# Cross-attention and a mixture of experts on one core: eight full pairs listed from the first four groups and computed ahead of the full list

**Trace summary.** One profiled execution on the slowest core, in us unless ns is written; L12 is line 12 of the kernel. 1 busy time (PEld: TensorE's weight loads), 2 busy tenths in 40 slices (PEclk: granted clock), 3 DMA queues, 4 the chain that ended last, 5 costly groups with the idle time before them and its releaser, 6 DMA issues.

```text
span 419.1 us, 9883 instructions
## 1 busy us (share of the span) xinstructions
PE 406.4 (97%) x3211; PEld 377.1 (90%) x3211; DVE 311.4 (74%) x690; ACT 287.4 (69%) x585; POOL 280.6 (67%) x271
## 2 busy tenths in 40 slices
PE   8999899989999999999999999999999999999993
PEld 3788676556999999999999999999999999999993
DVE  6579978985877677777777777867777777777772
ACT  2489876364767776767777676777676777777672
POOL 7007574647377667777776766776777777777775
PEclk9999969999999999999999999999999999999998
DMA  6948875654876777543433333343334343333333
GB/s 184 346 153 276 283 241 181 228 178 119 289 166 144 176 180 167 127 62 52 63 64 64 51 55 60 56 68 66 52 51 63 51 63 64 64 51 56 59 60 63
DMA packets 34625, 50.26 MB, mean 120 GB/s; under 512 B 3846, under 2 KB 26023, under 8 KB 34599
## 3 DMA queue, kind: packets, MB, share of 16 engines
q0 software_dynamic: 13440, 19.19, 27.4%
q1 hardware_dynamic: 19815, 29.84, 22.5%
q10 hardware_dynamic: 1344, 0.92, 0.7%
HBM read 32.24 MB, written 17.70 MB: 119 GB/s over the span
## 4 chain that ended last, share of the span: by engine, by line
PE 45%; POOL 24%; issue 16%; DVE 6%; DMA 3%; ACT 2%; POOLq 2%; SPq 0%; ACTq 0%; DVEq 0%
POOL out_rows L523 15%; PE GT L1269 11%; PE UP L1269 11%; PE Y L1297 10%; POOL xt L511 8%; PE W L1114 3%; PE S L1139 3%; PE O L1188 2%; PE XT L1259 2%; DMA xg<-in_x 2%; DVE xg L911 1%; DMA out_rows<-y,idx 1%; POOLq L60 1%; POOLq L540 1%; ACT ex L614 1%
## 5 line engine op out<-in xcount | busy, mean ns | idle before, releaser
L523 POOL DMA_INDIRECT out_rows<-y,idx x68 | 159.7, 2349 | 64.6 <-ACT y L685 51.1
L1057 DVE TENSOR_TENSOR gu<-raw,gu 128x1024 fp32r<-128x1024 f32 x70 | 85.8, 1226 | 62.7 <-ACT gu L661 58.4
L1269 PE MATMUL GT<-xtT,gu 128*128 128x256 f32 x828 | 113.4, 286 | 0.0
L1269 PE MATMUL UP<-xtT,gu 128*128 128x256 f32 x828 | 110.6, 283 | 0.0
L1269 PEld LDWEIGHTS UP<-xtT,gu 128*128 128x128 f32 x828 | 104.3, 192 | 0.0
L1269 PEld LDWEIGHTS GT<-xtT,gu 128*128 128x128 f32 x828 | 103.8, 191 | 0.1
L1297 PE MATMUL Y<-dn,hT 128*128 128x256 f32 x816 | 103.5, 283 | 0.0
L1297 PEld LDWEIGHTS Y<-dn,hT 128*128 128x128 f32 x816 | 100.4, 192 | 0.0
L511 POOL DMA_INDIRECT xt<-xn_rows,idx x74 | 75.2, 1017 | 27.4 <-issue 22.2
L661 ACT CAST gu<-raw 128x1024 fp32r x68 | 70.8, 1042 | 30.7 <-PE UP L1269 29.4
L1078 DVE TENSOR_TENSOR hid<-hid,UP 128x512 f32<-128x512 f32 x68 | 46.5, 684 | 9.7 <-PE UP L1269 9.7
(11 more groups left out here) (172 smaller groups left out, 396.8 us busy)
## 6 DMA issues: line engine op xcount, KB each, us to landing
raw<-in_weights SPq DMA_DIRECT2D x32, 384.0 KB
xn_rows<-pay SPq DMA_DIRECT2D x8, 528.0 KB, 3.4
xTg<-in_xT SPq DMA_DIRECT2D x8, 512.0 KB, 4.4
xg<-in_x SPq DMA_DIRECT2D x8, 512.0 KB, 6.2
out_rows<-xg SPq DMA_DIRECT2D x8, 512.0 KB, 4.1
xt<-xn_rows,idx POOLq DMA_INDIRECT x74
out_rows<-y,idx POOLq DMA_INDIRECT x68
kr<-in_ctx_rows SPq DMA_DIRECT2D x1, 308.0 KB
```

The source lines that it names most:

```text
L523: gp.indirect_dma_start(out=out, out_offset=bass.IndirectOffsetOnAxis(ap=idx[:, 2 * j + t:2 * j + t + 1], axis=0), in_=y[:, j % 2, t, :], ...
L1057: return tt(out=out, in0=whole, in1=high.bitcast(F32), op=ALU.subtract)
L1269: last = mm(bank[:, h * PT:(h + 1) * PT], gu[:, pw, q, c, w, h * P:(h + 1) * P], xtT[:, b, px, c], start=(h == 0 and c == 0 and n == 0), s ...
```

**Timings so far.**

| | us |
|---|---|
| median of 3 runs | 417.91 (417.90 to 418.08) |
| span of the profiled execution | 419.1 |
| PE busy in it | 406.4 (97%) |
| DVE busy | 311.4 (74%) |
| ACT busy | 287.4 (69%) |
| POOL busy | 280.6 (67%) |
| PE matmuls to gate and up (L1269) | 113.4 + 110.6 |
| PE matmuls to Y (L1297) | 103.5 |

**Reference program.**

```python
x = x + tanh(g_xattn) * attention(layernorm(x), ctx, ctx)      # x 4 x 1024 x 256, ctx 4 x 77 x 256
xf = layernorm(x).reshape(4096, 256)
routing = softmax(xf @ router_w.T)                             # 8 experts
top_w, top_i = top_k(routing, 2)
top_w = top_w / sum(top_w)
# for each token and each of its two experts e, hidden width 512:
h = silu(xf @ w_gate[e].T) * (xf @ w_up[e].T)
x = x + tanh(g_ffn) * sum over the two of top_w * (h @ w_down[e].T)
```

**Patch.** After group 3 the expert counts are taken, and eight full pairs are chosen from the tokens of groups 0 to 3. Their list is a matmul of 32 units in group 5, decoded there; their first gather is issued at the head of group 6, and TensorE transposes its rows before the attention of group 7. ScalarE and VectorE split pair 0's weights in groups 6 and 7. The counts and ranks of the last group, and then the list of all other pairs, are made behind pairs 0 to 5; one key per choice takes the place of the start of each expert, and the code is multiplied into `at_tile`, no longer into `at_low`. Weights of experts 0 to 2 are loaded three parts a group. ScalarE's share of the last group's rows is gone; tiles lie elsewhere in SBUF.

```diff
+EACH = 3
+EARLY = GROUPS // 2
+EU = EARLY * CU
+FULL = 8
+ETILES, LTILES = 2 * FULL, TILES - 2 * FULL
+KEY = N // P
...
         def each_pair(eng, turn):
-            with eng.Fori(0, LEAST // XR) as i:
+            carried = None
+            for j in range(FULL):
+                carried = turn(j, j % XR, j // XR, carried)
+            with eng.Fori(FULL // XR, LEAST // XR) as i:
...
# SyncE
                 if k >= GROUPS // 2:
-                    e, part = divmod(PARTS // 2 * (k - GROUPS // 2), PARTS)
-                    load_weights(e, range(part, part + PARTS // 2))
+                    for ahead in range(EACH):
+                        e, part = divmod(EACH * (k - GROUPS // 2) + ahead, PARTS)
+                        load_weights(e, range(part, part + 1))
...
# GpSimd
             for k in range(GROUPS):
+                if k == GROUPS - 2:
+                    pool.wait_ge(early_idx_ready, 1)
+                    for r in range(2):
+                        pool.wait_ge(xn_stored[r], 16 * EARLY // 2)
+                    for t in range(2):
+                        gather(0, t)
+                if k == GROUPS - 1:
+                    for j in range(1, AHEAD):
+                        for t in range(2):
+                            gather(j, t)
                 routed(k)
                 normed_rows(k)
                 weighed(k)
...
             def pair_out(j):
+                if j + AHEAD == FULL:
+                    pool.wait_ge(idx_ready, 1)
+                    pool.wait_ge(pads_stored, 16)
+                    for r in range(2):
+                        pool.wait_ge(xn_stored[r], 16 * GROUPS // 2)
+                        pool.wait_ge(x2_stored[r], 16 * GROUPS // 2)
+                    pool.wait_ge(tables_ready, 1)
...
# ScalarE, in the loop over groups
                 sum_squares2(k)
+                if k == GROUPS - 2:
+                    act.wait_ge(early_experts_ready, 1)
+                    first = weights_of(0)
+                    act.wait_ge(raw_loaded, 16 * PARTS * (first + 1))
+                    act.sem_inc(passed_act)
+                    nc.scalar.copy(gu[:, 0, 0], gate_up_of(first, 0)).then_inc(gu_high[0], 1)
...
+                if k == GROUPS - 2:
+                    tile_highs(0, 0)
-            for u in range(CU):
-                nc.scalar.activation(apart[:, u], iota_p[:, :, 0], ACT.Square, bias=low_last[:, u:u + 1], scale=-1.0
-                                     ).then_inc(apart_ready, 1)
...
# VectorE, in the loop over groups
+                if k == GROUPS - 1:
+                    dve.wait_ge(early_experts_ready, 1)
+                    first = weights_of(0)
+                    cut_gate_up(0, first, 0)
                 dve.wait_ge(attn_ready, k + 1)
...
+                    if k == GROUPS - 1:
+                        tile_lows(0, 0)
...
-                coded(behind)
+                if k == EARLY + 1:
+                    hot = at_tiles(0, EU, ETILES)
+                    coded(0, EU, ETILES, hot).then_inc(early_tile_hot, 1)
+                if k == GROUPS - 1:
+                    cut_gate_up(0, first, 1)
...
+                if k == EARLY + 1:
+                    dve.wait_ge(early_list_ready, 1)
+                    ts(idx[:, 0:ETILES], L[:, LIST:LIST + ETILES], float(N // 2), None, ALU.add).then_inc(early_idx_ready, 1)
...
+            cut_down(0, first, 0)
             share(last_group)
+            at_lows(last_group - 1, 0, 8)
             tile_lows(1, 1)
...
+            def chunks_hot(lo, hi):
+                after(stepping[0])
+                for c in range(lo, hi):
+                    hots[c] = at_tiles(c * CHUNK, (c + 1) * CHUNK, LTILES)
+
+            def chunks_coded(lo, hi):
+                for c in range(lo, hi):
+                    coded(c * CHUNK, (c + 1) * CHUNK, LTILES, hots[c]).then_inc(tile_hot, 1)
...
+            def behind_pair(j):
+                if j == 0:
+                    last_ranks()
+                if j == 1:
+                    last_lows()
+                if j == 2:
+                    tile_keys()
+                    chunks_hot(0, 1)
+                if j == 3:
+                    chunks_hot(1, 4)
+                    chunks_coded(0, 1)
+                if j == 4:
+                    chunks_coded(1, 4)
+                if j == 5:
+                    tables()
 
             def turn(j, s, i, e=None, behind=2):
...
                 gate_up(j, 1)
+                if type(j) is int and j == 5:
+                    decode()
                 if behind > 1:
                     tile_lows(j + 2, s % 2)
...
+                if type(j) is int and j < FULL:
+                    behind_pair(j)
...
# TensorE
+            def early_list():
+                pe.wait_ge(early_tile_hot, 1)
+                for u in range(EU):
+                    last = mm(L[:, LIST:LIST + ETILES], at_low[:, u // 2, :, u % 2], at_tile[:, u // 2, 0:ETILES, u % 2],
+                              start=(u == 0), stop=(u == EU - 1))
+                last.then_inc(early_list_ready, 1)
...
+            def late_list():
+                for u in range(UNITS):
+                    if u % CHUNK == 0:
+                        pe.wait_ge(tile_hot, u // CHUNK + 1)
+                    last = mm(L[:, LIST:LIST + LTILES], at_low[:, u // 2, :, u % 2], at_tile[:, u // 2, :, u % 2],
+                              start=(u == 0), stop=(u == UNITS - 1))
+                last.then_inc(list_ready, 1)
...
             for k in range(GROUPS - 1):
+                if k == GROUPS - 2:
+                    transpose_pair(0, 0, 0)
                 pe.wait_ge(rows_added, (k + 1) * G)
                 attention(k + 1)
                 if k > 0:
                     keep_busy(3, ET)
                 if k + 2 < GROUPS:
                     transpose_exp(k + 2)
+                if k == EARLY + 1:
+                    early_list()
                 ranks(k)
...
             def turn(j, s, i, none=None, behind=2):
                 b = s % 2
                 gate(j, b, 1)
                 up(j, b, 1)
+                if type(j) is int and j == 0:
+                    last_counts()
+                if type(j) is int and j == 5:
+                    late_list()
                 if behind > 1:
                     transpose_pair(j + 2, (s + 2) % XR, i + (s + 2) // XR)
```

More of the change, by code:

```diff
@@ L105, in moe_flamingo @@
         graw = sb("graw", [P, 2], F32, a)
-        kpos = sb("kpos", [G, G, KR], F32, a)
+        qpos = sb("qpos", [G, SEQ // G], F16, a)
+        qrow = sb("qrow", [G, BATCH, SEQ // G], BF16, a)
+        krow = sb("krow", [G, BATCH, G * KR], BF16, a)
+        krT = sb("krT", [P, BATCH, DC, KR], F32, a)
+        xTg = sb("xTg", [P, 2, DC, G * P], F32, a)
+        squares = sb("squares", [P, G, D], F32, a)
+        ex = sb("ex", [P, 2, G, CTX], F32, a)
+        vw = sb("vw", [CTX, BATCH, OW], F32, a)
+        eT = sb("eT", [CTX, G * P], F32, a)
+        squares2 = sb("squares2", [P, G, D], F32, a)
+        lg0 = sb("lg0", [P, G, RW], F32, a)
+        lg1 = sb("lg1", [P, G, RW], F32, a)
+        sr = sb("sr", [P, 2, G, RW], F32, a)
+        xg = sb("xg", [P, XS * G, D], F32, a)
+        pay = sb("pay", [P, 2, G, ROW], F32, a)
         tri = sb("tri", [P, P], BF16, a)
@@ L156, in moe_flamingo @@
         high = sb("high", [P, UNITS], I32, a)
[L157 to L162, removed]
+        key = sb("key", [P, UNITS], F16, a)
+        lift = sb("lift", [P, LTILES], F32, a)
+        size = sb("size", [P, LTILES], F32, a)
+        none = sb("none", [P, LTILES], F32, a)
         J = sb("J", [1, PAIRS], F32, a)
@@ L166, in moe_flamingo @@
         ntf = sb("ntf", [P, NE], F32, a)
+        left = sb("left", [P, NE], F32, a)
         cum = sb("cum", [P, NE], F32, a)
-        start = sb("start", [P, NE], BF16, a)
+        ends = sb("ends", [P, NE + 1], F32, a)
+        early = sb("early", [P, NE], F32, a)
+        shift = sb("shift", [P, NE], F32, a)
+        step_to = sb("step_to", [P, NE], F32, a)
         one8 = sb("one8", [P, NE], F32, a)
-        past = sb("past", [1, PAIRS, NE], F32, a)
+        past = sb("past", [P, LTILES, NE], F32, a)
+        swept = sb("swept", [P, LTILES, NE], F32, a)
+        passed = sb("passed", [P, LTILES], F32, a)
+        at_key = sb("at_key", [P, LTILES, 2], F16, a)
         tex = sb("tex", [1, PAIRS], F32, a)
@@ L334, in load_weights @@
             def load_weights(e, parts):
-                if 0 < e < 4 and parts[0] == 0:
+                if 0 < e < EACH and parts[0] == 0:
                     sp.wait_ge(raw_loaded, 16 * PARTS * e)
@@ L439, in _ @@
             gp.memset(one8[:], 1.0)
+            gp.memset(shift[:], float(KEY))
+            gp.memset(ends[:, 0:1], 0.0)
             gp.memset(tri[:], 1.0)
@@ L697, in _ @@
-            last.then_inc(last_low_ready, 1)
-            nc.scalar.preload_act_table_set("silu_and_others")
[L699 to L706, removed]
+            front, back = range(G // 2), range(G // 2, G)
@@ new lines, in _ @@
+            inverse_sqrt(0)
```

(228 more changed lines are left out.)

295 lines of the change are left out of this document (78 added, 217 removed).

**Outcome.** The edit cost 2.1% of the run time.

| | before | changed |
|---|---|---|
| median, us | 418.0 (4 runs, 417.9 to 420.95) | 427.53 (4 runs, 426.57 to 428.69) |
| ratio | 1 | 1.0213, 95% interval 1.0175 to 1.0252 |
| span of the profiled execution, us | 419.1 | 424.9 |

The kernel became 9.5 us slower by the medians, 8.9 us by the ratio. Medians are over all timed executions, ratios leave out those in a slower state. The two pages differ by 5.8 us only. In the runs here a timed execution is 1.7 to 1.9 us longer than its span (changed: 426.63 and 424.9), so the page of before belongs to an execution of about 420.9 us, some 3 us over its median. Its windows show why.

A forecast was written before the change was run, and what follows sets the result against it. TensorE was taken to set the pace of the pairs, 76 matmuls or 9.05 us each, so only work before or between them counts. Terms -6.4 + 3.1 + 3 + 3 = +2.7 us; predicted 420.0 us, range 412.0 to 425.0.

The forecast's parts named there:

- a sum of +2.7 us: Whole kernel: -6.4 from pair 0's earlier first product, +3.1, +3 and +3 given back in the pairs.
- early list: Group 5 on TensorE, behind the transposes: VectorE was to wait for it, estimated at 2.5 us.
- the head start: Before the pairs: VectorE's first product of pair 0 was to come near 97.1 instead of 103.53, 6.4 us earlier.
- A sinking clock: TensorE's clock may sink while it waits for the gather; no size given, not in the sum.
- given back in the pairs: During the pairs: losses of 3.1, 3 and 3 us set against the 6.4 us gained before them.
- The late list: Between pairs on TensorE: 64 matmuls, costing 3.1 us.
- VectorE's list work: During the pairs: some 12 us of work against 2.3 us of mostly scattered idle time a pair, about 3 us lost.
- The wait for pair 8's gather: After turn 5's tables: the gather waits for them, and its 4.7 us reach 3 us past the transposes needing it.
- The strongest way to the other side: Gather back before last attention, list work in idle time: some 11 us gained, 3.1 lost, 410 us; faster by over 0.2%: 0.32.

**Why the prediction was wrong.**

- The direction was right, the size wrong: a sum of +2.7 us on a start at 418 was forecast, written as 420.0 with a range to 425.0, though the sum makes 420.6. Measured were 427.5.
- The main cause of the slowdown: engines wait in program order for gathers that come too late. TensorE stood 14.8 us before the transposes of gathered rows, 7.0 for pair 0, 4.4 for pair 1, 3.4 for pair 8, and ran part of what followed at half clock. With the attention of group 7 put ahead of pair 0's transposes (and the splits of those rows moved back with them), the ratio to before fell from 1.0213 to 1.0055; with GpSimd's wait for the tables moved behind pair 8's gather alone, to 1.0052; with both, to 0.9868, 413.6 us. The early list itself is sound: without these two waits it gains 5.5 us.
- The step that failed is the head start: pair 0's first product on VectorE was to come 6.4 us earlier. It came at 100.4, 4.8 us ahead of the profile of before (105.2), and that execution was itself about 3 us late. The turns of the pairs then started 2.4 us ahead of the same profile, so nothing is left of the head start in the timed runs. The first part of that step held: VectorE waited 2.0 us for the early list (2.5 forecast), and the gather went out at 75.2, which is the 78.3 of the forecast less those 3 us. Four things behind it were missed.
  - From the first issue to pair 0's transposes it took 6.2 us, not 4.7.
  - Transposes and attention took 1.1 and 5.1 us at half clock, not 0.7 and 2.6. So VectorE got that attention at 87.6 (86.3 forecast, on times of an execution that was 3 us late: some 4 us later than forecast). A sinking clock was named and left out of the sum.
  - Pair 1's gather was not priced at all. GpSimd issues it only behind group 6, whose shares wait for that same late attention, so it goes out at 89.9 and TensorE has its rows at 98.1. TensorE waited 4.4 us more for them, and VectorE 2.7 us ahead of its first product.
  - From there to the first turn TensorE took 6.3 us, at half clock. With the full clock two other kernels took 3.65 us for the same work.
- What is given back in the pairs came to 8.6 us, 9.1 were forecast. That they agree is partly luck, since the parts don't. The late list cost 2.0 us and not 3.1: it has 62 columns and not 78, and the 3.1 had some 0.4 us of waiting for VectorE and ScalarE in them. VectorE's list work cost 1.7 us and not 3: the first turns keep their 9.1 us, and only those from turn 3 to turn 5 are longer. The wait for pair 8's gather cost 3.4 us (3 forecast), and 1.3 us of half clock behind it were not forecast.
- The strongest way to the other side was that the gather is back before the last attention is due and the list work fits in. It named the right condition, the gather not in the way of that attention. Its 410 us was near what came when that and the tables' wait were both removed, 413.6, and waits for the gathers of pairs 0 and 1 were left even then (3.6 and 1.7 us).
- That VectorE's list work, a third of the forecast loss, might set the pace of all the early pairs fell as a theory: a start 7.5 us earlier by the attention's place alone went through all those turns, and 6.6 us of it reached the end.
- That the three parts of weights a group slow the gathers fell too: with two parts TensorE had the rows at 81.8 and 98.3 us, no earlier, and the kernel took 434.0 us, since ScalarE waited 8.5 us for an expert's weights.

**What to carry to other kernels.**

When work of a later stage is put into an earlier one, write down for each engine what stands behind the new wait in its program. A transpose that waits for a gather belongs behind everything whose inputs are already there; a gather should wait for its own indices and nothing else. And follow the second gather as well as the first: it may hang on the very result that the first one delays.

**What the runs showed of the hardware.**

- A gather's instruction on GpSimd takes about 1 us, but its rows were there 4.70 us after the start of the last issue in one place and 6.75 us in another. The Trainium skill, page "Perfetto Trace Analysis", section "DMA Instruction — SWDGE (GPSIMD)", says that the profiler's interval for such an instruction ends when the descriptors are written, not when the data has moved; the trace agrees, 0.97 us against 4.70. More than half of the difference between the gathers lies ahead of the transfer. By the trace's packet records, the first packet moves 4.4 us after the first issue for pair 1, 3.3 us for pair 0, and 1.9 us for the first gather of the kernel before; the packets of the two issues then take 2.9, 2.4 and 2.3 us. Why the start is so late is open: it isn't the amount of weights in flight (with two parts a group instead of three it was 4.3 us for pair 1), and the two gathers issued behind it were not taken away.
- In the changed kernel the granted clock fell to 1.2 GHz (0.50) while TensorE idled 7.0 us before pair 0's transposes. In one execution with 32 dummy matmuls in that wait it was 0.50 from 82.5 us on, behind 9.4 us of dense matmuls and an idle time of only 2.17 us. With 18 dummies and both waits out of the way it fell at 86 us, behind transposes at the full clock, in the second of two waits of 1.27 and 1.92 us. The Trainium skill, page "TensorE: Matmul & The Clock Gate", section "What's actually happening", has the clock set by how busy TensorE was of late; the trace agrees in direction. But dummy matmuls in one wait were no sure cure: in the changed kernel they took the ratio from 1.0213 to 1.0114, and with both waits out of the way it was 0.9920 with them and 0.9868 without.
- What the half clock costs shows where the same work ran at either level: from pair 1's transposes to the first turn, 6.28 us at 0.53 and 3.65 us at 1.00.
- The same stretch between 50 and 70 us ran at 0.65 to 0.76 of the clock in two profiled executions and at 0.96 to 1.00 in six others, worth some 3 us at the end. Two pages are worth comparing only after their clock rows are.
